# Self-attention on one core: PE gets an order of its own, and ACT copies late probabilities and values

## The chip, the core and the metric

One core of a Trainium2 chip runs the whole program. PE is TensorE (matmuls and transposes), DVE is VectorE, ACT is ScalarE, POOL is GpSimd, and SP issues the DMAs. The metric is the device time of one execution in microseconds; lower is better. The span of a profile runs from its first to its last instruction.

## The reference, cut to what matters

A decoder block in float32: self-attention, cross-attention and a quantised feed-forward part, one behind the other, each with its residual. Only the self-attention is touched. It has 16 sequences of 224 tokens, 512 channels and 16 heads of 32:

```python
qkv = (layernorm(x) @ Wqkv.T).reshape(b, n, 3, H, dh)       # b=16, n=224, H=16, dh=32
q_rot, k_rot = _rotate(q, cos, sin), _rotate(k, cos, sin)
scores = einsum('bhqd,bhkd->bhqk', q_rot, k_rot) / sqrt(dh) + decay_bias
scores = where(causal, scores, -inf)
attn = softmax(scores, axis=-1)
out = einsum('bhqk,bhkd->bhqd', attn, v)
x = x + out.transpose(0, 2, 1, 3).reshape(b, n, d) @ Wo.T
```

## The kernel before

`self_attention` (L221) works on one sequence, here called a batch, at a time, and in it on four groups of four heads. One batch and group is a **slot**; slots 0 to 3 make a batch. Queries go in two halves of 112; the first sees 112 keys, the second 224. Matmuls of precise operands are split into a high and a low part and take three passes (`split_matmul`, L63), so that a PSUM result that feeds a matmul is written out twice: its high part by ACT, the rest (the low part) by DVE.

Three things overlap in a slot. For its own group: the scores (`scores`, L449; three PSUM tiles of three passes), bias and row maxima (`maxima`, DVE, L641), exponentials (`exponents`, ACT, L537). For the group of the slot before: reciprocals of the sums (DVE, L656) and the division (`divide`, POOL, L704). For the group two slots back: the probabilities are turned by PE in three steps t0, t1, t2 (`turn_prob`, L459): t0 and t1 turn the part that both halves of the queries share (`early`), t2 the part that only the second half sees (`late`). The results are copied out of two PSUM banks that alternate, `early` by ACT (`early_prob`, L546), `late` by DVE (`late_prob`, L661); t2 takes the bank of t0. Then PE weighs the values (`weigh_values`, w0, L478), which needs both copies, and ACT and DVE write the high and the low part of the result (L555, L669).

Between these stand **pieces** p0 to p5, given for each slot in the table `PIECES`: `qk` turns queries and keys of the next group (one PSUM tile; ACT and DVE write high and low parts); `pr` 0 to 5 are the projections of the next batch, each twelve matmuls of 512 columns (0 to 3 are rotated by DVE and POOL into queries and keys, 4 and 5 are the values, which DVE copies, `copy_v`, L621); `wo` 0 and 1 are the output projection of the batch before, with its residual on DVE; `va`, `no`, `xt` are variance, normalising and turning of the x of two batches ahead. `qk`, `pr`, `wo`, `w0` and `xt` share three PSUM banks in rotation: a piece waits until the tile three pieces back has been read.

The order in a slot is one list, `ORDER`, which every engine walks (`walk`, L311), doing the items that concern it: S scores, m maxima, r reciprocals, e exponents. Each engine takes its instructions in that order, and semaphores hold it where data or a buffer is missing; `proj_read` tells PE that a projection has been read. Batch 0 is written out, batches 1 to 12 are a hardware loop of six turns of two batches, and the last three are written out again.

Of the kernel before, what the change touches and what calls it, by code (L numbers as in the profile page):

```python
# [18 lines left out]
TQ = SEQ // 2  # L19
# [14 lines left out]
def at(b, per, n):  # L34

    return b * per + n
# [184 lines left out]
def self_attention(nc, ident, x, wqkv_t, wo_t, theta_base, log_xi, pi_gate, e_gate, x1, NB=BATCH):  # L221
# [5 lines left out]
    with semaphores(nc) as new_semaphore, ExitStack() as ctx:  # L227
# [6 lines left out]
        def sem(name):  # L234
            return new_semaphore("a_" + name)
# [38 lines left out]
        x_in, res_in, x1_out = sem("x_in"), sem("res_in"), sem("x1_out")  # L274
        var_done, root_done, norm_done = sem("var_done"), sem("root_done"), sem("norm_done")
        xt_done, xt_high, xt_low = sem("xt_done"), sem("xt_high"), sem("xt_low")
        proj_done, proj_read = sem("proj_done"), sem("proj_read")
        rot_done = sem("rot_done")
        qkt_done, qkt_high, qkt_low = sem("qkt_done"), sem("qkt_high"), sem("qkt_low")
        score_done, score_read = sem("score_done"), sem("score_read")  # L280
# [7 lines left out]

        ORDER = "S m r p0 t0 t1 t2 e p1 w0 p2 p3 p4 p5".split()
        PIECES = [[("qk", 1), ("pr", 0), ("pr", 1), None, None, None],
# [3 lines left out]


        BANK = {}
        for g in range(AG):
# [8 lines left out]
        def bank_of(*item):  # L308
            return shared_bank[BANK[item]]

        def walk(b, g, par, ahead, back, do):  # L311

            pb, pg, pp = (b, g - 2, par) if g >= 2 else (b - 1, g + 2, 1 - par)
            for o in ORDER:
                kind, n = o[0], int(o[1:] or 0)
                if kind == "p":
                    if PIECES[g][n] is None or PIECES[g][n][0] not in do:
                        continue
                    kind, n = PIECES[g][n]
                    if kind == "wo":  # L320
                        if back:
                            do["wo"](b - 1, n, 1 - par)
                    elif kind == "qk" and n:
                        do["qk"](b, n, par)
                    elif kind in ("va", "no", "xt"):
                        if ahead > 1:
                            do[kind](b + 2, n, par)
                    elif ahead:
                        do[kind](b + 1, n, 1 - par)
                elif kind not in do:  # L330
                    continue
                elif kind in "tw":
                    if g >= 2 or back:
                        do[kind](pb, pg, n, pp)
                elif kind == "r":
                    if g or back:
                        do["r"](*((b, g - 1) if g else (b - 1, AG - 1)))
                else:
                    do[kind](b, g)
# [54 lines left out]
        def _(pe):  # L394
# [9 lines left out]
            def released(item, b):  # L404

                kind, n = item[0], item[1]
                if kind == "w":
                    return pv_low, at(b, 4, n + 1)
                if kind == "qk" and n:
                    return qkt_low, at(b, 4, n + 1)  # L410
                return {"xt": (xt_low, at(b + 2, 2, n + 1)), "pr": (proj_read, at(b + 1, 6, n + 1)),
                        "qk": (qkt_low, at(b + 1, 4, 1))}[kind]

            def turn_x(f, q, par):
# [7 lines left out]
            def project(f, n, par):  # L422

                q, part = n % 2, n // 2
                pe.wait_ge(xt_low, at(f, 2, 2))
                bank = take_bank(("pr", n), proj_read, at(f, 6, n + 1))
                for k in range(KD):
                    m = split_matmul(pe, bank[0:TQ, 0:D], [t[:, k, q * TQ:(q + 1) * TQ] for t in xnt],
                                     [t[:, k, part * D:(part + 1) * D] for t in wqkv], k == 0, k == KD - 1)
                m.then_inc(proj_done, 1)  # L430
# [47 lines left out]
            def weigh_values(b, g, n, par):  # L478

                pe.wait_ge(early_done, at(b, 8, 2 * g + 2))  # L480
                pe.wait_ge(late_done, at(b, 4, g + 1))
                pe.wait_ge(proj_read, at(b, 6, 6))
                bank = take_bank(("w", g, n), pv_low, at(b, 4, g + 1))
                for h in range(GH):
                    r, d = slice(h * ADH, (h + 1) * ADH), slice(g * P + h * ADH, g * P + (h + 1) * ADH)
                    pe.matmul(bank[r, 0:SEQ], v[par][:, 0, d], early[:, h, :], start=True, stop=False)
                for h in range(GH):
                    r, d = slice(h * ADH, (h + 1) * ADH), slice(g * P + h * ADH, g * P + (h + 1) * ADH)
                    m = pe.matmul(bank[r, TQ:SEQ], v[par][:, 1, d], late[:, h, :], start=False, stop=True)
                m.then_inc(pv_done, 1)  # L490

            def slot(b, g, par, ahead, back):
                if g == 0 and back and not (isinstance(b, int) and b > NB - 3):
                    for item, bank in BANK.items():
                        if not (item[0] == "w" and item[1] >= 2) and item[0] != "wo":
                            held[bank] = released(item, b - 1)
                walk(b, g, par, ahead, back, do)

            do = {"S": scores, "t": turn_prob, "w": weigh_values, "xt": turn_x, "pr": project, "qk": turn_qk, "wo": output}

# [12 lines left out]
        def _(act):  # L513
# [29 lines left out]
                        act.activation(prob[g][:, h, c], prob[g][:, h, c], ACT.Exp, bias=neg_max[:, q, h:h + 1],  # L543
                                       scale=SCALE, accum_out=total[:, q, h:h + 1]).then_inc(exp_done, 1)

            def early_prob(b, g, n, par):  # L546
                if n == 2:
                    return
                act.wait_ge(turn_done, at(b, 12, 3 * g + n + 1))
                wait(act, pv_done, at(b, 4, g))  # L550
                bank = turn_bank[(3 * g + n) % 2]
                act.activation(early[:, 2 * n:2 * n + 2, :], bank[0:TQ, 0:2 * SEQ].rearrange("p (h k) -> p h k", h=2),
                               ACT.Copy).then_inc(early_done, 1)

            def high_attn(b, g, n, par):  # L555
                act.wait_ge(pv_done, at(b, 4, g + 1))
                act.activation(attnt[par][0][:, g, :], bank_of("w", g, n)[:, 0:SEQ], ACT.Copy).then_inc(pv_high, 1)

            do = {"e": exponents, "t": early_prob, "w": high_attn, "no": root_guess, "xt": high_x, "qk": high_qk}

            def slot(b, g, par, ahead, back):
                walk(b, g, par, ahead, back, do)

            def last():
                par = (NB - 1) % 2
                for g in (AG - 2, AG - 1):
                    for n in range(2):
                        early_prob(NB - 1, g, n, par)
                    high_attn(NB - 1, g, 0, par)

            act.preload_act_table_set("natural_log_exp_and_others")
# [3 lines left out]
        def _(dve):  # L575
# [25 lines left out]
            def rotate(f, n, par):  # L601
# [8 lines left out]
                s = sin[:, q, :, :].rearrange("p h f -> p (h f)")  # L610
                dve.tensor_tensor(a, src, c[:, :, None].broadcast_to([TQ, D // 2, 2]), ALU.mult)
                dve.scalar_tensor_tensor(r[:, :, 0], src[:, :, 1], -1.0, s, ALU.mult, ALU.mult)
                dve.tensor_tensor(r[:, :, 1], src[:, :, 0], s, ALU.mult).then_inc(proj_read, 1)

            def projection(f, n, par):
                if n < 4:
                    rotate(f, n, par)
                else:
                    copy_v(f, n - 4, par)

            def copy_v(f, q, par):  # L621
                dve.wait_ge(proj_done, at(f, 6, 4 + q + 1))
                dve.tensor_copy(v[par][:, q, :], bank_of("pr", 4 + q)[0:TQ, 0:D]).then_inc(proj_read, 1)

            def low_qk(b, g, par):
                i, bank = g % 2, bank_of("qk", g)
# [31 lines left out]
                wait(dve, prob_done, at(b, 8, 2 * g))  # L658
                dve.reciprocal(inv_total[:, :, :], total[:, :, :]).then_inc(recip_done, 1)  # L659

            def late_prob(b, g, n, par):  # L661
                if n < 2:
                    return
                dve.wait_ge(turn_done, at(b, 12, 3 * g + 3))
                wait(dve, pv_done, at(b, 4, g))
                bank = turn_bank[(3 * g + 2) % 2]
                dve.tensor_copy(late[:, :, :], bank[0:TQ, 0:GH * TQ].rearrange("p (h k) -> p h k", h=GH)).then_inc(late_done, 1)

            def low_attn(b, g, n, par):  # L669
                dve.wait_ge(pv_high, at(b, 4, g + 1))  # L670
                dve.tensor_tensor(attnt[par][1][:, g, :], bank_of("w", g, n)[:, 0:SEQ], bits(attnt[par][0][:, g, :]),
                                  ALU.subtract).then_inc(pv_low, 1)

            do = {"m": maxima, "r": reciprocals, "t": late_prob, "w": low_attn, "va": variance, "no": normalise, "xt": low_x,
                  "pr": projection, "qk": low_qk, "wo": residual}

            def slot(b, g, par, ahead, back):
                walk(b, g, par, ahead, back, do)

            def front0():  # L680

# [2 lines left out]
            def last():  # L684
                par = (NB - 1) % 2
                reciprocals(NB - 1, AG - 1)
                for g in (AG - 2, AG - 1):
                    late_prob(NB - 1, g, 2, par)
                    low_attn(NB - 1, g, 0, par)
                for q in range(NQ):  # L690
                    residual(NB - 1, q, par)
# [4 lines left out]
        def _(pool):  # L696
            def add_rotated(f, n, par):
                if n >= 4:
                    return
                i = n % 2  # L700
                pool.wait_ge(proj_read, at(f, 6, n + 1))
                pool.tensor_tensor(qk[par][:, n // 2, n % 2, :], rot_a[:, i, :], rot_b[:, i, :], ALU.add).then_inc(rot_done, 1)

            def divide(b, g):  # L704
# [7 lines left out]
            do = {"r": divide, "pr": add_rotated}  # L712

            def slot(b, g, par, ahead, back):
                walk(b, g, par, ahead, back, do)

            steps(pool, lambda: first(do), slot, lambda: divide(NB - 1, AG - 1), lambda: None)

# [1745 lines left out]
```

## Time and profile before

| | us |
|---|---|
| runs before: median (lowest to highest of 3) | 3903.27 (3901.8 to 3903.59) |
| the profiled execution | 3898.35 |
| its span | 3896.7 |
| self-attention in it, from the first turn of x to the last output | 56 to 962 |
| batches 1 to 14 of it | 767.85 |

Over the span PE is busy for 3200.0 us (82%), DVE for 2538.7, ACT for 1908.0 and POOL for 1301.8; the granted clock of TensorE is 0.939 in the mean. A row of the timeline reads: start, time taken, engine, line, operation, out<-in, count, and in brackets how long the engine had been idle before it and what ended that. "issue" means that the profile shows nothing that it waited for. Matmuls are pipelined: a row's time is longer than the distance to the next.

### The profile page before, as it was taken

To read this page: it belongs to the slowest core of one execution; us is meant where nothing else is said; L and a number is where in the kernel's file an instruction comes from. 1 tells how busy PE (TensorE), PEld (TensorE's weight loads), DVE (VectorE), ACT (ScalarE), POOL (GpSimd) and SP (SyncE) were. 2 spreads that over 40 slices of the span, in tenths; PEclk is the share of its full clock that TensorE was granted. 3 is DMA by queue.
4 is the path that set the end of the run, shared out by engine and by line. 5 is a ranking of instruction groups with operands and counts; after the bars stand their busy time and mean duration, and the time that the engine had idled before them with its cause. 6 is when DMAs were issued, how large, how long until landed. Compare 5 with 4: busy or idle time off the path is not lost. (4 is left out here: it accounts for less than half of the span.)

```text
span 3896.7 us, 58050 instructions
## 1 busy us (share of the span) xinstructions
PE 3200.0 (82%) x17440; PEld 2337.0 (60%) x17440; DVE 2538.7 (65%) x4417; ACT 1908.0 (49%) x4369; POOL 1301.8 (33%) x1166
## 2 busy tenths in 40 slices
PE   3777787786894999999999999999981999991499
PEld 2555565664673666666666666666651887870387
DVE  5666666675664666666666666666666665777853
ACT  2544444454443544444445445444443434776763
POOL 2222222222342555555555555555550110000000
PEclk9899999998996999999999999999995999995799
DMA  1000100001333111111111111111105455788874
GB/s 58 21 19 29 29 25 18 29 24 45 104 120 88 40 39 38 44 44 36 42 44 42 43 30 44 44 39 32 41 10 199 152 160 180 259 283 328 291 257 152
DMA packets 289061, 342.91 MB, mean 88 GB/s; under 512 B 137760, under 2 KB 162336, under 8 KB 287776
## 3 DMA queue, kind: packets, MB, share of 16 engines
q1 hardware_dynamic: 284608, 320.40, 26.2%
q0 software_dynamic: 4320, 20.97, 1.4%
q8 instruction: 55, 0.90, 0.1%
q14 instruction: 78, 0.64, 0.1%
HBM read 228.04 MB, written 113.25 MB: 88 GB/s over the span
## 5 line engine op out<-in xcount | busy, mean ns | idle before, releaser
L1541 POOL TENSOR_TENSOR b_summed<-b_summed,b_expo 125x448 f32<-125x448 f32 x512 | 606.1, 1184 | 389.8 <-ACT b_expo L1367 366.8
L1455 DVE TENSOR_REDUCE b_neg_max<-b_max 112x1 fp32r<-112x750 f32 x512 | 479.8, 937 | 384.6 <-PE b_max L1258 382.7
L1367 ACT ACTIVATE b_expo<-b_score 125x448 f32<-125x448 f32 x768 | 405.1, 542 | 523.9 <-PE b_score L1278 512.2
L1258 PE MATMUL b_max<-b_k_split,b_q_twice 128*112 128x512 f32 (+1 forms) x1024 | 299.8, 374 | 78.2 <-DVE b_neg_max L1455 77.8
L1292 PE MATMUL b_pv<-b_expo,b_v 125*64 125x224 f32 x3072 | 348.0, 362 | 0.0
L709 POOL TENSOR_TENSOR a_prob<-a_prob,a_inv_total 112x448 f32<-112x448 f32 (+1 forms) x128 | 164.7, 1308 | 477.5 <-DVE a_inv_total L659 477.5
L1278 PE MATMUL b_score<-b_q_twice,b_k_split 128*125 128x448 f32 x768 | 296.6, 386 | 28.6 <-ACT b_expo L1367 28.5
L1278 PE MATMUL b_score<-b_q_max,b_k_max 128*125 128x448 f32 x768 | 281.6, 367 | 0.0
L1258 PEld LDWEIGHTS b_max<-b_k_split,b_q_twice 128*112 128x112 f32 x1024 | 146.5, 176 | 222.3 <-DVE b_neg_max L1455 152.6
L1292 PEld LDWEIGHTS b_pv<-b_expo,b_v 125*64 125x64 f32 x3072 | 198.3, 136 | 114.8 <-issue 48.3
L67 PE MATMUL d_prod<-f_wd_high,f_d_ot_high 128*128 128x512 f32 x336 | 132.7, 395 | 140.4 <-DVE f_d_ot_low L2366 140.4
L543 ACT ACTIVATE a_prob<-a_prob,a_neg_max 112x112 f32<-112x112 f32 (+1 forms) x512 | 215.2, 424 | 48.3 <-DVE a_inv_total L659 46.0
L67 PE MATMUL b_piece<-b_wkv_high,b_cpair_high 128*125 128x512 f32 x384 | 154.5, 402 | 42.1 <-POOL b_cpair_low L1522 39.7
L531 ACT ACTIVATE a_qt_high<-a_shared 128x224 fp32r<-128x224 f32 x64 | 22.9, 358 | 335.4 <-PE a_shared L437 335.4
L1950 ACT ACTIVATE f_g_out<-g_prod 128x512 f32<-128x512 f32 x168 | 100.0, 595 | 175.0 <-PE g_prod L69 173.8
L1278 PEld LDWEIGHTS b_score<-b_q_twice,b_k_split 128*125 128x125 f32 x768 | 143.1, 186 | 69.4 <-ACT b_expo L1367 40.6
L1541 POOL TENSOR_TENSOR b_summed<-b_expo 125x448 f32<-125x448 f32 x128 | 148.1, 1157 | 106.9 <-ACT b_expo L1367 106.8
L67 PE MATMUL a_shared<-a_wqkv_high,a_xnt_high 128*112 128x512 f32 x384 | 175.1, 456 | 5.9 <-DVE a_kpad_low L631 3.1
L1338 ACT ACTIVATE b_kv<-b_piece 125x512 f32<-125x512 f32 x96 | 57.4, 598 | 246.2 <-PE b_piece L69 246.2
L1460 DVE TENSOR_TENSOR b_q_max<-b_piece,b_own_tile 4x448 fp32r<-4x448 f32 x128 | 78.3, 612 | 137.3 <-PE b_piece L1265 135.2
L68 PE MATMUL a_shared<-a_wqkv_high,a_xnt_low 128*112 128x512 f32 x384 | 164.1, 427 | 0.0
L69 PE MATMUL a_shared<-a_wqkv_low,a_xnt_high 128*112 128x512 f32 x384 | 162.2, 422 | 0.0
(303 smaller groups left out, 8613.8 us busy)
## 6 DMA issues: line engine op xcount, KB each, us to landing
b_q<-qn SPq DMA_DIRECT2D x512, 56.0 KB, 2.0
b_craw<-in_ctx_t_dram SPq DMA_DIRECT2D x96, 250.0 KB, 2.8
gate<-f_g_out SPq DMA_DIRECT2D x84, 256.0 KB, 2.0
f_g_in<-gate SPq DMA_DIRECT2D x42, 512.0 KB, 3.8
up<-f_g_out SPq DMA_DIRECT2D x84, 256.0 KB, 2.2
f_o_u<-up SPq DMA_DIRECT2D x42, 512.0 KB, 9.1
f_d_p<-gated SPq DMA_DIRECT2D x72, 256.0 KB, 4.4
f_d_u<-up SPq DMA_DIRECT2D x72, 256.0 KB, 4.7
```

What stands on the lines that cost most here:

```text
L67: pe.matmul(out, sh, mh, start=start, stop=False)
L68: pe.matmul(out, sl, mh, start=False, stop=False)
L69: return pe.matmul(out, sh, ml, start=False, stop=stop)
L543: act.activation(prob[g][:, h, c], prob[g][:, h, c], ACT.Exp, bias=neg_max[:, q, h:h + 1], scale=SCALE, accum_out=total[:, q, h:h + 1]).th ...
L709: pool.tensor_tensor(pr[:, :, c0:c1], pr[:, :, c0:c1], inv_total[:, q, :, None].broadcast_to([TQ, GH, c1 - c0]), ALU.mult).then_inc(prob_d ...
L1258: m = pe.matmul(max_bank[0:TQ, c0:c1], q_twice[:, h, q * TQ:(q + 1) * TQ], k_split[:, j, c0:c1], start=True, stop=True)
L1278: m = pe.matmul(bank, keys[:, j, cols], queries[:, 2 * u:2 * u + 2, :].rearrange("p h t -> p (h t)"), start=i == 0, stop=i == 1)
L1292: m = pe.matmul(pv_bank[u % 2][h * XD:(h + 1) * XD, 0:SEQ], v[:, t, j, :], expo[place(u, t)][:, h * SEQ:(h + 1) * SEQ], start=t == 0, stop ...
L1367: act.activation(expo[place(u, t)][:, :], score_bank[t % 2][0:CW, 0:2 * SEQ], ACT.Exp).then_inc(exp_done, 1)
L1455: dve.tensor_reduce(neg_max[:, s:s + 1], max_bank[0:TQ, 0:CTX], AX.X, ALU.max, negate=True).then_inc(max_done, 1)
L1541: pool.tensor_tensor(summed[u % 2][:, :], first_[:, :], second[:, :], ALU.add).then_inc(summed_done, 1)
L1950: act.activation(out[n % 4][:, :], prod_bank[n % 4][:, :], ACT.Copy).then_inc(copied, 1)
```

## The change

Each engine now walks a list of its own: PE and POOL `ORDER`, DVE `DVE_ORDER`, ACT `ACT_ORDER`. In PE's list piece p1 stands between t1 and t2, and p2 and p3 ahead of w0; `PIECES` is filled so that each slot has one long piece in each of the two places. `no` moves from slot 2 to slot 3, `va` within slot 2. ACT makes the late copy, between the early copies and the exponents, and the copy of values, behind the exponents. `proj_read` becomes two semaphores: `rot_read` (DVE has read a projection that is rotated) and `v_done` (ACT has copied values).

```diff
-        ORDER = "S m r p0 t0 t1 t2 e p1 w0 p2 p3 p4 p5".split()
-        PIECES = [[("qk", 1), ("pr", 0), ("pr", 1), None, None, None],
-                  [("qk", 2), ("pr", 2), ("pr", 3), None, None, None],
-                  [("qk", 3), ("va", 0), ("pr", 4), ("no", 0), ("wo", 0), None],
-                  [("qk", 0), ("wo", 1), ("pr", 5), None, ("xt", 0), ("xt", 1)]]
-
+        ORDER = "S m r p0 t0 t1 p1 t2 e p2 p3 w0 p4 p5".split()
+        DVE_ORDER = "S m r p0 p6 p1 p2 p3 w0 p4 p5".split()
+        ACT_ORDER = "S m r p0 t0 t1 p6 t2 e p1 p2 p3 w0 p4 p5".split()
+        PIECES = [[("qk", 1), ("pr", 0), ("pr", 1), None, None, None, None],
+                  [("qk", 2), ("pr", 2), ("pr", 3), None, None, None, None],
+                  [("qk", 3), ("pr", 4), ("va", 0), ("wo", 0), None, None, None],
+                  [("qk", 0), ("wo", 1), ("pr", 5), None, ("xt", 0), ("xt", 1), ("no", 0)]]
...
-        def walk(b, g, par, ahead, back, do):
+        def walk(order, b, g, par, ahead, back, do):
...
-                bank = take_bank(("pr", n), proj_read, at(f, 6, n + 1))
+                bank = take_bank(("pr", n), *((rot_read, at(f, 4, n + 1)) if n < 4 else (v_done, at(f, 2, n - 3))))
...
-                pe.wait_ge(proj_read, at(b, 6, 6))
+                pe.wait_ge(v_done, at(b, 2, 2))
...
-            def early_prob(b, g, n, par):
-                if n == 2:
-                    return
+            def turned_prob(b, g, n, par):
                 act.wait_ge(turn_done, at(b, 12, 3 * g + n + 1))
                 wait(act, pv_done, at(b, 4, g))
                 bank = turn_bank[(3 * g + n) % 2]
+                if n == 2:
+                    act.activation(late[:, :, :], bank[0:TQ, 0:GH * TQ].rearrange("p (h k) -> p h k", h=GH), ACT.Copy).then_inc(late_done, 1)
+                    return
                 act.activation(early[:, 2 * n:2 * n + 2, :], bank[0:TQ, 0:2 * SEQ].rearrange("p (h k) -> p h k", h=2),
                                ACT.Copy).then_inc(early_done, 1)
+
+            def copy_v(f, n, par):
+                if n < 4:
+                    return
+                act.wait_ge(proj_done, at(f, 6, n + 1))
+                act.activation(v[par][:, n - 4, :], bank_of("pr", n)[0:TQ, 0:D], ACT.Copy).then_inc(v_done, 1)
...
-            def copy_v(f, q, par):
-                dve.wait_ge(proj_done, at(f, 6, 4 + q + 1))
-                dve.tensor_copy(v[par][:, q, :], bank_of("pr", 4 + q)[0:TQ, 0:D]).then_inc(proj_read, 1)
...
-            def late_prob(b, g, n, par):
-                if n < 2:
-                    return
-                dve.wait_ge(turn_done, at(b, 12, 3 * g + 3))
-                wait(dve, pv_done, at(b, 4, g))
-                bank = turn_bank[(3 * g + 2) % 2]
-                dve.tensor_copy(late[:, :, :], bank[0:TQ, 0:GH * TQ].rearrange("p (h k) -> p h k", h=GH)).then_inc(late_done, 1)
```

PE in slot 2 (second batch of a loop turn), before, from the turn of queries and keys to the first matmuls of the projection of values. `a_shared` is a tile in one of the three rotating banks, `a_turn` one of the two turn banks:

```order
L437 MATMUL a_shared<-ident,a_qk 128x112 x4
...
L472 MATMUL a_turn<-ident,a_prob 112x112 x8
L43 REGISTER_ALU
L475 MATMUL a_turn<-ident,a_prob 112x112 x4
L486 MATMUL a_shared<-a_early,a_v 32x224 x4
L489 MATMUL a_shared<-a_late,a_v 32x112 x4
L43 REGISTER_ALU
L67 MATMUL a_shared<-a_wqkv_high,a_xnt_high 112x512
```

The same place now (of each piece of twelve matmuls its first three):

```order
L438 MATMUL a_shared<-ident,a_qk 128x112 x4
...
L473 MATMUL a_turn<-ident,a_prob 112x112 x8
...
L67 MATMUL a_shared<-a_wqkv_high,a_xnt_high 112x512
L68 MATMUL a_shared<-a_wqkv_high,a_xnt_low 112x512
L69 MATMUL a_shared<-a_wqkv_low,a_xnt_high 112x512
...
L476 MATMUL a_turn<-ident,a_prob 112x112 x4
L67 MATMUL a_shared<-a_wo_high,a_attnt_high 112x512
...
L487 MATMUL a_shared<-a_early,a_v 32x224 x4
L490 MATMUL a_shared<-a_late,a_v 32x112 x4
```

The projection has moved from behind the weighing of values to ahead of the third turn, and half of the output projection from behind it to ahead of the weighing.

ACT in slot 3, before, from the split of the keys to the end of the loop's turn:

```order
L534 ACTIVATE a_kpad_high<-a_shared 32x224 x4
L549 REGISTER_ALU
L552 ACTIVATE a_early<-a_turn 112x448
...
L543 ACTIVATE a_prob,a_total<-a_prob,a_neg_max 112x112 x4
L543 ACTIVATE a_prob,a_total<-a_prob,a_neg_max 112x224 x4
L557 ACTIVATE a_attnt_high<-a_shared 128x224
L522 ISA
L43 ISA
L524 ACTIVATE a_xnt_high<-a_shared 128x4x112
```

And now:

```order
L554 ACTIVATE a_early<-a_turn 112x448
L518 REGISTER_ALU
L519 ACTIVATE a_root<-a_var 112x2
L520 ACTIVATE a_root<-a_root 112x2
L552 ACTIVATE a_late<-a_turn 112x448
L544 ACTIVATE a_prob,a_total<-a_prob,a_neg_max 112x112 x4
L544 ACTIVATE a_prob,a_total<-a_prob,a_neg_max 112x224 x4
L560 REGISTER_ALU
L561 ACTIVATE a_v<-a_shared 112x512
L565 ACTIVATE a_attnt_high<-a_shared 128x224
```

The late copy and the root now stand between the early copies and the exponents, and the copy of values between the exponents and the high part of the result; behind that follow the high parts of x, as before.

## Rows read from the trace of the kernel before

**Rows 1.** Stages: start:end, us; busy (instructions) by engine; clock; DMA share; GB/s.

```profile
139.32:907.17 767.85, 608.36 (x3747) 460.12 (x3746) 520.53 (x1166) 375.98 (x1398) 216.13 (x168) 0.93 0.09 25
416.65:468.07 51.42, 42.48 (x272) 32.26 (x270) 37.33 (x85) 26.88 (x101) 15.44 (x12) 0.97 0.09 27
468.07:529.77 61.70, 44.90 (x271) 33.77 (x270) 37.58 (x85) 26.96 (x101) 15.43 (x12) 0.89 0.08 23
1300.00:1400.00 100.00, 91.91 (x542) 62.19 (x539) 68.72 (x104) 47.93 (x101) 53.94 (x49) 1.00 0.17 42
```

**Rows 2.** PE's waits in batches 1 to 14: who waited for whom, us, times, longest.

```profile
PE a_turn L475 <- ACT a_early L552: 90.6, 56, 1.6
PE a_shared L486 <- DVE a_late L667: 34.4, 5, 7.8
PE a_shared L486 <- issue: 34.3, 14, 2.5
```

**Rows 3.** The same waits over the whole self-attention, 55 to 962 us.

```profile
PE a_turn L475 <- ACT a_early L552: 99.1, 64, 1.6
...
PE a_shared L486 <- issue: 46.5, 21, 3.1
```

**Rows 4.** Timeline of PE in slot 2 of a plain batch.

```profile
439.96 0.37 PE L67 MATMUL a_score<-a_kpad_high,a_qt_high 128*112 128x448 f32 x1
...
444.75 0.59 PE L475 MATMUL a_turn<-ident,a_prob 112*112 112x112 f32 x4 [1.64 <-ACT a_early L552]
447.81 0.59 PE L486 MATMUL a_shared<-a_early,a_v 112*32 112x224 f32 x8 [2.47 <-issue]
...
449.67 0.63 PE L69 MATMUL a_shared<-a_wqkv_low,a_xnt_high 128*112 128x512 f32 x1
...
451.99 0.39 PE L69 MATMUL a_shared<-a_wqkv_low,a_xnt_high 128*112 128x512 f32 x1
```

**Rows 5.** Timeline of PE in slot 3 of that batch.

```profile
460.85 0.46 PE L67 MATMUL a_shared<-a_wo_high,a_attnt_high 128*112 128x512 f32 x1
...
463.79 0.59 PE L486 MATMUL a_shared<-a_early,a_v 112*32 112x224 f32 x8
```

**Rows 6.** Timeline of ACT in the slot of rows 4.

```profile
442.71 1.41 ACT L534 ACTIVATE a_kpad_high<-a_shared 32x224 fp32r<-32x224 f32 x4
444.15 0.98 ACT L552 ACTIVATE a_early<-a_turn 112x448 f32<-112x448 f32 x2
445.35 0.39 ACT L543 ACTIVATE a_prob<-a_prob,a_neg_max 112x112 f32<-112x112 f32 x1 [0.23 <-DVE a_inv_total L659]
...
448.79 0.36 ACT L557 ACTIVATE a_attnt_high<-a_shared 128x224 fp32r<-128x224 f32 x1
```

**Rows 7.** Timeline of DVE in the slot of rows 4.

```profile
441.52 1.67 DVE L648 TENSOR_TENSOR a_prob<-a_score,a_decay 112x448 f32<-112x448 f32 x3
...
445.48 1.58 DVE L631 TENSOR_TENSOR a_kpad_low<-a_shared,a_kpad_high 32x224 fp32r<-32x224 f32 x4
447.08 0.62 DVE L667 COPY a_late<-a_turn 112x448 f32<-112x448 f32 x1
...
454.30 1.00 DVE L592 TENSOR_SCALAR a_xn<-a_xn,a_moments,a_root 112x512 f32<-112x512 f32 x2
```

**Rows 8.** Timeline of PE and DVE in slot 0 behind a turn of the loop.

```profile
468.07 0.44 PE L67 MATMUL a_score<-a_kpad_high,a_qt_high 128*112 128x448 f32 x1
...
477.47 1.69 DVE L648 TENSOR_TENSOR a_prob<-a_score,a_decay 112x448 f32<-112x448 f32 x3 [7.70 <-issue]
...
484.04 0.98 PE L486 MATMUL a_shared<-a_early,a_v 112*32 112x224 f32 x8 [7.76 <-DVE a_late L667]
```

**Rows 9.** The early copies: ns of one, least, median, most; first and last start.

```profile
L552 ACT ACTIVATE a_early<-a_turn x128: 525/538/544, 114.6 to 950.3; 112x448 f32<-112x448 f32 x128
```

**Rows 10.** From the page's costliest groups: busy us, mean ns, idle before.

```profile
L1338 ACT ACTIVATE b_kv<-b_piece 125x512 f32<-125x512 f32 x96 | 57.4, 598 | 246.2 <-PE b_piece L69 246.2
```

**Rows 11.** DMA queues from 470 to 480 us: packets, MB, share of 16 engines.

```profile
q14 instruction: 3, 0.02, 0.7%
```

More of the change, by code:

```diff
@@ L276, in self_attention @@
         xt_done, xt_high, xt_low = sem("xt_done"), sem("xt_high"), sem("xt_low")
-        proj_done, proj_read = sem("proj_done"), sem("proj_read")
+        proj_done, rot_read, v_done = sem("proj_done"), sem("rot_read"), sem("v_done")
         rot_done = sem("rot_done")
@@ L309, in bank_of @@
             return shared_bank[BANK[item]]
-        def walk(b, g, par, ahead, back, do):
+        def walk(order, b, g, par, ahead, back, do):
             pb, pg, pp = (b, g - 2, par) if g >= 2 else (b - 1, g + 2, 1 - par)
-            for o in ORDER:
+            for o in order:
                 kind, n = o[0], int(o[1:] or 0)
@@ L410, in released @@
                     return qkt_low, at(b, 4, n + 1)
-                return {"xt": (xt_low, at(b + 2, 2, n + 1)), "pr": (proj_read, at(b + 1, 6, n + 1)),
+                return {"xt": (xt_low, at(b + 2, 2, n + 1)), "pr": (rot_read, at(b + 1, 4, n + 1)) if n < 4 else (v_done, at(b + 1, 2, n - 3)),
                         "qk": (qkt_low, at(b + 1, 4, 1))}[kind]
@@ L496, in slot @@
                             held[bank] = released(item, b - 1)
-                walk(b, g, par, ahead, back, do)
+                walk(ORDER, b, g, par, ahead, back, do)
             do = {"S": scores, "t": turn_prob, "w": weigh_values, "xt": turn_x, "pr": project, "qk": turn_qk, "wo": output}
@@ L557, in high_attn @@
                 act.activation(attnt[par][0][:, g, :], bank_of("w", g, n)[:, 0:SEQ], ACT.Copy).then_inc(pv_high, 1)
-            do = {"e": exponents, "t": early_prob, "w": high_attn, "no": root_guess, "xt": high_x, "qk": high_qk}
+            do = {"e": exponents, "t": turned_prob, "w": high_attn, "pr": copy_v, "no": root_guess, "xt": high_x, "qk": high_qk}
             def slot(b, g, par, ahead, back):
-                walk(b, g, par, ahead, back, do)
+                walk(ACT_ORDER, b, g, par, ahead, back, do)
             def last():
@@ L566, in last @@
                 for g in (AG - 2, AG - 1):
-                    for n in range(2):
-                        early_prob(NB - 1, g, n, par)
+                    for n in range(3):
+                        turned_prob(NB - 1, g, n, par)
                     high_attn(NB - 1, g, 0, par)
@@ L612, in rotate @@
                 dve.scalar_tensor_tensor(r[:, :, 0], src[:, :, 1], -1.0, s, ALU.mult, ALU.mult)
-                dve.tensor_tensor(r[:, :, 1], src[:, :, 0], s, ALU.mult).then_inc(proj_read, 1)
+                dve.tensor_tensor(r[:, :, 1], src[:, :, 0], s, ALU.mult).then_inc(rot_read, 1)
             def projection(f, n, par):
@@ L617, in projection @@
                     rotate(f, n, par)
-                else:
-                    copy_v(f, n - 4, par)
-            def copy_v(f, q, par):
-                dve.wait_ge(proj_done, at(f, 6, 4 + q + 1))
-                dve.tensor_copy(v[par][:, q, :], bank_of("pr", 4 + q)[0:TQ, 0:D]).then_inc(proj_read, 1)
             def low_qk(b, g, par):
@@ L672, in low_attn @@
                                   ALU.subtract).then_inc(pv_low, 1)
-            do = {"m": maxima, "r": reciprocals, "t": late_prob, "w": low_attn, "va": variance, "no": normalise, "xt": low_x,
+            do = {"m": maxima, "r": reciprocals, "w": low_attn, "va": variance, "no": normalise, "xt": low_x,
                   "pr": projection, "qk": low_qk, "wo": residual}
             def slot(b, g, par, ahead, back):
-                walk(b, g, par, ahead, back, do)
+                walk(DVE_ORDER, b, g, par, ahead, back, do)
             def front0():
@@ L687, in last @@
                 for g in (AG - 2, AG - 1):
-                    late_prob(NB - 1, g, 2, par)
                     low_attn(NB - 1, g, 0, par)
@@ L700, in add_rotated @@
                 i = n % 2
-                pool.wait_ge(proj_read, at(f, 6, n + 1))
+                pool.wait_ge(rot_read, at(f, 4, n + 1))
                 pool.tensor_tensor(qk[par][:, n // 2, n % 2, :], rot_a[:, i, :], rot_b[:, i, :], ALU.add).then_inc(rot_done, 1)
@@ L714, in slot @@
             def slot(b, g, par, ahead, back):
-                walk(b, g, par, ahead, back, do)
+                walk(ORDER, b, g, par, ahead, back, do)
             steps(pool, lambda: first(do), slot, lambda: divide(NB - 1, AG - 1), lambda: None)
```

## The prediction

> **What bounds the kernel now.** The change is inside self-attention, the first 962 of 3896.7 us, so I read the waits of that stage before anything of the whole span. The stage runs 16 batches of four slots, one for each group of four heads. Batches 1 to 14 are alike and take 767.85 us; PE is busy for 608.36 of them [rows 1], DVE for 520.53, ACT for 375.98. So PE is the busiest, but it is idle for 159.5 us, and the waits say where: 90.6 us ahead of the third turn L475 (56 times, every slot, 1.62 us each), 34.3 us ahead of the weighing of values L486 (14 times, once a batch, 2.45 us), and 34.4 us ahead of L486 five times more [rows 2]. These three make 159.3: nothing else holds PE.
>
> The timeline shows why. In slot 2 the third turn starts at 444.75 after 1.64 us of waiting for ACT [rows 4]: it writes the PSUM bank that the first turn filled, and ACT copies that bank out (early, from 444.15) only behind the split of the keys (four pieces from 442.71) [rows 6]. Then L486 waits until 447.81 [rows 4] for the late copy, which DVE makes at 447.08 [rows 7], behind its row maxima (from 441.52) and the low parts of the keys (from 445.48). In the other slots a long piece stands between L475 and L486 and hides this: in slot 3 the output projection from 460.85 to 463.79, and L486 follows it without a wait [rows 5].
>
> The five long waits are the turns of the loop over pairs of batches: DVE stands still for 7.70 us ahead of L648 with no engine to wait for, and PE then waits 7.76 us for the late copy [rows 8]. It happens at five of the loop's turns [rows 2].
>
> The clock costs too. After the two gaps of slot 2 PE runs eight or so matmuls at 0.63 us instead of 0.39 [rows 4], 1.2 instead of 2.4 GHz; a plain batch has a granted clock of 0.97 over 51.42 us, a batch with a loop turn 0.89 over 61.70 us [rows 1].
>
> **The change part by part.**
>
> *A long piece between the second and the third turn.* Each slot has two long pieces (a projection, or half of the output projection), some 2.9 us each (460.85 to 463.79 [rows 5]). Now the first of them always stands ahead of the third turn and the second ahead of L486. No matmul is added. Counted from a slot's first score matmul, ACT ends the first early copy at about 4.7 us (444.15 + 0.54, less 439.96 [rows 4, 6, 9]). PE has issued the second turn at 3.0 us (444.75 less the wait of 1.64 and some 0.15 for the last matmul's tail, less 439.96) and now reaches the third at 3.0 + 2.8 = 5.8 us, so the wait of 1.62 us goes, with 1.1 us to spare: **-90.6 us**. What is late next is looked for below.
>
> *The late copy on ACT.* It stands behind the early copies and ahead of the exponentials. Its price is that of the early copy, of the same shape: 0.54 us [rows 9] (DVE needs 0.62 [rows 7]). ACT waits for the third turn, which ends at 6.4 us, copies until 7.0, and only then begins the exponentials, which were free to start at 5.4 (445.35 less 439.96). They take 3.4 us (445.35 to 448.79 [rows 6]), so ACT ends them at 10.4. Queued behind them are the copy of values and the high part of the attention output; the next slot's first need of ACT is 2.4 us into that slot, at about 12.4. So ACT closes with about a microsecond to spare in a slot with a copy of values (below), two without. PE's L486 starts at 9.1, after the late copy's 7.0: the wait of slot 2 goes: **-34.3 us**.
>
> *The copy of values on ACT.* Twice a batch, 112x512; the nearest row has 125x512 in 0.598 us [rows 10]. DVE is relieved of it. It stands behind the exponentials, at 10.4 to 11.0. Who waits: the projection's bank is needed again three pieces later. In slot 3 the copy of the last projection holds the bank of the second turn of x; PE comes to it at about 10.3 and waits until 11.1: **+0.75 us** in 14 batches, **+10.5 us**. In slot 2 the same bank is wanted only in the next slot, and nothing waits.
>
> *Pieces that move with it.* The variance, the normalising and the root of the next x move by a piece or a slot. DVE in slot 3: maxima, keys' low parts until 7.4, then normalising until 9.0 (1.00 us for its two passes [rows 7], 0.6 for the steps of the root), then the residual until 9.7, both ahead of the first turn of x at 10.0, which needs them. I cost this at nothing; the cover is 0.3 us, and if it is gone, each microsecond costs 14 us over the 14 batches. The loads of x that SP issues keep their places and have a slot or more of slack. GpSimd's division needs DVE's reciprocals, which stay at about 5 us, and is used a slot later: nothing.
>
> *The clock.* With the gaps of slot 2 gone, so is its slow stretch: 0.03 x 51.42 = 1.5 us a batch, **-21 us**. That PE keeps the clock when it is dense is shown by the cross-attention stage: 91.91 of 100 us busy at a granted clock of 1.00 [rows 1].
>
> *The loop turn.* Its price is not fixed by any row, since both loops change length: counted in the built programs, DVE's goes from 268 to 244 instructions, ACT's from 273 to 301 (with the readings of its sums). In each turn 3 packets of instructions are fetched within 10 us of DVE's halt [rows 11]; today DVE with 268 halts and ACT with 273 does not, so length alone doesn't decide. Three outcomes. (a) Nobody halts: 0. (b) ACT takes over a halt of 6.9 us, from about 1 us into slot 0: keys' high part 5.4 us late, first early copy at 10.1 instead of 4.7, third turn held by 10.1 - 5.8 = 4.3 us. (c) DVE halts as now: PE no longer waits for a late copy, but for the bank that DVE's low keys release, 15.1 us into the slot (484.04 less the slot's start at 468.07, less 0.9 for the late copy and its hand-over [rows 8]) against 9.1 without: 6.0 us, and 2.4 us for the slow clock behind it (44.90 against 42.48 us busy [rows 1]), 8.4 in all. Since the instructions leave the engine that halts I take a value between (a) and (b), 2.0 us, without loss of clock: 10 us for five turns in place of 34.4 + 5 x 2.4 = 46.4, **-36 us**; ends 0 and 42. The Trainium skill (Runtime: NRT & Kernel Launch, "Instruction fetch mechanics") says that a taken branch whose target has left the engine's small instruction window must wait for a DMA; the three packets agree. By it a shorter DVE loop may stay resident and a longer ACT loop drop out, which is (b), 21 us in place of my 10.
>
> *First and last batch.* Over the whole stage the two waits are 99.1 and 46.5 us [rows 3], so 8.5 and 12.2 lie outside batches 1 to 14. Batch 0 turns only in its slots 2 and 3, and the last batch has no projections to fill with, but its late copy no longer queues behind DVE's maxima. I take **-8 us**, ends 0 and -20.
>
> *Sum.* -90.6 - 34.3 + 10.5 - 21 - 36 - 8 = -179 us. Cross-check: 608.4 us busy, less 21 and 12 for the clock, plus 10.5 and 10, is 596 against 767.85, -172, and -8 for the ends: -180. The profiled execution took 3898.35 us (span 3896.7), so it becomes about 3718; the median before, 3903.27, is 4.9 us higher, which I carry over: **3723 us**.
>
> **The rivals.**
>
> *The halt stays on DVE* (case c). For it: the halt is DVE's now. Against: DVE's loop gets 24 instructions shorter. 3723 - 10 + 42 = 3755 us.
>
> *ACT becomes the bound.* ACT now runs a chain in each slot: keys, two early copies, a wait for the third turn, late copy, exponentials, values, output. For it: its margin is only about 1 us in slots 2 and 3, and its start hangs on PE. Against: 376 + 14 x (4 x 0.54 + 2 x 0.6) = 423 of some 596 us busy. If the chain is longer by 1.7 us than I count, each slot grows by 0.7: 56 x 0.7 = 39 us, 3762 us.
>
> *The change doesn't do what it says*: the piece ahead of the third turn waits itself, for its bank or for x, so that half of the 90.6 us comes back, and the slow clock of slot 2 with it: 3723 + 45 + 21 = 3789 us. Against it: each bank's release, followed three pieces back, comes before PE wants it, but for the one I counted; the closest is the 0.3 us above.
>
> *Slower: the clock.* If denser work made PE run at the lower of its two levels, the work of a batch, about 41 us, would take up to twice as long. The average batch takes 767.85 / 14 = 54.8 us now, 42.6 in my sum; it becomes slower when over 12.2 us, 30% of the work, runs at the lower level. All of it would give 14 x (42.6 + 41 - 54.8) = 403 us more than now, and at half of it 3903 + 14 x (42.6 + 20.5 - 54.8) = 4019 us. Against it: the row of cross-attention at 1.00, and that the slow stretches here follow gaps. The Trainium skill (TensorE: Matmul & The Clock Gate, "What's actually happening") says that the throttled state is the default and that activity releases it, which the rows bear out.
>
> **How the numbers follow.** Forecast 0.68 (3690 to 3745); halt stays on DVE 0.12; ACT bound 0.13; half filled 0.04; slower 0.03. For the range: all ends good, 3723 - 10 (no halt) - 10.5 (no wait for the bank) - 12 (the ends) = 3690, which I don't expect together; 3695 to 3780 holds the forecast and the first two rivals. A difference under 0.2%, 8 us, is about what a measurement of this kernel can't tell from none. Faster 0.95, same 0.02, slower 0.03.
>
> **What would show it.** The wait ahead of the third turn should be gone but in the last batch, likewise the 2.45 us ahead of L486; a plain batch should take 41 to 43 us at a granted clock of 1.00, its slots about 10 us, slot 3 about 11.5 with a wait of 0.5 to 1 us ahead of the second turn of x, released by ACT's copy of values. The late copy should be about 0.54 us on ACT. At the loop's turns either ACT or nobody should halt, PE losing under 5 us. I am wrong if PE waits ahead of L486 or ahead of a projection in each slot, if the slots are near 11 us with ACT as releaser, or if the clock is not 1.00 in plain batches.

## The result and the profile after

| | before | after |
|---|---|---|
| median (lowest to highest of 4) | 3902.53 (3899.4 to 3903.59) | 3690.74 (3687.76 to 3695.44) |
| profiled execution | 3898.35 | 3688.69 |
| its span | 3896.7 | 3687.0 |

The ratio of the runs is 0.946 (95% interval 0.9443 to 0.9476): 5.4% faster. The prediction was 3723 us with a range from 3695 to 3780; the time lies 4 us under the range and 32 us under the forecast.

First the windows of the kernel after, in the form of [rows 1]: batches 1 to 14, a plain batch, a batch behind a loop turn, the pieces ahead of and behind them, and all stages behind self-attention.

```profile
127.76:701.01 573.25, 564.92 (x3747) 432.98 (x3745) 479.82 (x1082) 407.23 (x1479) 216.53 (x168) 1.00 0.12 33
415.67:456.69 41.02, 40.49 (x271) 31.02 (x270) 34.74 (x80) 29.39 (x107) 15.46 (x12) 1.00 0.13 35
456.69:497.80 41.11, 40.48 (x269) 30.93 (x269) 34.55 (x78) 29.04 (x106) 15.47 (x12) 1.00 0.11 33
55.00:127.76 72.76, 56.07 (x281) 42.83 (x281) 44.96 (x106) 30.46 (x110) 17.99 (x14) 0.93 0.05 13
701.01:755.00 53.99, 38.81 (x268) 28.61 (x264) 24.93 (x55) 30.42 (x108) 12.86 (x10) 0.87 0.09 28
760.96:3687.00 2926.04, 2492.00 (x13152) 1803.30 (x13152) 1910.89 (x3028) 1464.46 (x2755) 1039.37 (x930) 0.94 0.34 108
```

The same stretches of the kernel before:

```profile
55.00:139.32 84.32, 60.48 (x281) 45.09 (x281) 47.81 (x110) 27.74 (x104) 18.06 (x14) 0.86 0.04 11
907.17:962.00 54.83, 39.72 (x265) 29.55 (x263) 29.45 (x61) 25.78 (x97) 12.87 (x10) 0.88 0.09 26
967.54:3896.70 2929.16, 2491.47 (x13152) 1802.27 (x13152) 1911.23 (x3028) 1464.50 (x2755) 1040.15 (x930) 0.94 0.34 108
```

With 767.85 of [rows 1] the differences are -194.6 us in batches 1 to 14, -11.6 in batch 0 and ahead of it, -0.8 in the last batch, and -3.1 in stages that the change doesn't touch; with +0.4 between the stages that is the -209.7 of the spans. In batches 1 to 14 PE's busy time falls by 43.4 us at a granted clock of 1.00, and its idle time from 159.5 to 8.3.

PE's waits there, beside [rows 2], and ACT's:

```profile
PE a_shared L420 <- DVE a_xres L641: 5.1, 13, 0.4
PE a_turn L476 <- ACT a_early L554: 1.4, 3, 0.6
PE a_shared L420 <- ACT a_v L561: 0.2, 1, 0.2
```

```profile
ACT a_qt_high L532 <- issue: 17.6, 5, 3.8
```

The 90.6 us ahead of the third turn are down to 1.4, and both waits ahead of the weighing are gone. DVE no longer halts at the loop's turns; ACT does, for 3.5 us each. The timeline of PE in slot 3 and in slot 0 behind a turn (in place of [rows 5, 8]):

```profile
450.99 0.55 PE L476 MATMUL a_turn<-ident,a_prob 112*112 112x112 f32 x4
...
455.42 1.24 PE L420 MATMUL a_shared<-ident,a_xn 112*128 112x112 f32 x8 [0.41 <-DVE a_xres L641]
456.69 0.46 PE L67 MATMUL a_score<-a_kpad_high,a_qt_high 128*112 128x448 f32 x1
...
462.84 0.59 PE L476 MATMUL a_turn<-ident,a_prob 112*112 112x112 f32 x4
...
466.13 0.59 PE L487 MATMUL a_shared<-a_early,a_v 112*32 112x224 f32 x8
466.84 0.46 PE L67 MATMUL a_score<-a_kpad_high,a_qt_high 128*112 128x448 f32 x1
```

And of ACT in the same stretch (in place of [rows 6]):

```profile
451.58 0.55 ACT L552 ACTIVATE a_late<-a_turn 112x448 f32<-112x448 f32 x1 [0.84 <-PE a_turn L476]
452.02 0.38 ACT L544 ACTIVATE a_prob<-a_prob,a_neg_max 112x112 f32<-112x112 f32 x1
...
455.37 0.58 ACT L561 ACTIVATE a_v<-a_shared 112x512 f32<-112x512 f32 x1
455.85 0.34 ACT L565 ACTIVATE a_attnt_high<-a_shared 128x224 fp32r<-128x224 f32 x1
...
460.55 0.36 ACT L532 ACTIVATE a_qt_high<-a_shared 128x224 fp32r<-128x224 f32 x1 [3.30 <-issue]
```

PE goes from one piece to the next but for 0.41 us ahead of the turns of x and a gap inside that row (eight turns take 1.24 us here): the second four wait for the bank that the copy of values leaves at 455.95. Behind the loop's turn ACT stands idle for 3.30 us, in part of which it would have waited for PE, and slot 0 takes 10.15 us (456.69 to 466.84); plain slots take 9.8 by the starts of their scores.

### The profile page after: what moved, and what is told of

It is laid out like the page before. It is cut to its first block and busy times, and to the rows that moved or that the text cites. A ratio compares the mean times of both kernels' runs of the same rounds, so it can differ in the third digit from the quotient of the medians.

```text
span 3687.0 us, 58045 instructions
## 1 busy us (share of the span) xinstructions
PE 3151.8 (85%) x17440; PEld 2307.7 (63%) x17440; DVE 2490.0 (68%) x4321; ACT 1946.6 (53%) x4465; POOL 1301.3 (35%) x1166
## 5 line engine op out<-in xcount | busy, mean ns | idle before, releaser
L67 PE MATMUL a_shared<-a_wqkv_high,a_xnt_high 128*112 128x512 f32 x384 | 158.8, 414 | 4.4 <-DVE a_rot_b L621 3.1
L67 PEld LDWEIGHTS d_prod<-f_wd_high,f_d_ot_high 128*128 128x128 f32 x336 | 63.5, 189 | 155.8 <-DVE f_d_ot_low L2359 143.1
L1521 POOL TENSOR_TENSOR b_square<-b_kv 125x256 f32<-125x256 f32 x96 | 58.9, 613 | 271.3 <-ACT b_kv L1331 157.8
L68 PE MATMUL b_piece<-b_wkv_high,b_cpair_low 128*125 128x512 f32 x384 | 152.5, 397 | 0.0
```

Source lines behind the costliest of these rows:

```text
L67: pe.matmul(out, sh, mh, start=start, stop=False)
L68: pe.matmul(out, sl, mh, start=False, stop=False)
```

## The experiments

Theory: the pieces ahead of the third turn and of the weighing give most of the gain, and the copies on ACT matter only because they take the halt from DVE. Rivals: the copies are the gain; the halt belongs to the loop's turn or to the loads of x. Each of the first two kernels does one half of the change alone.

**Copies alone.** The lists of before, with DVE and ACT doing the copies as in the change:

```diff
+        ORDER = "S m r p0 t0 t1 t2 e p1 w0 p2 p3 p4 p5".split()      # and PIECES of before
+        DVE_ORDER = "S m r p0 p1 w0 p2 p3 p4 p5".split()
+        ACT_ORDER = ORDER
```

> Both copies on ACT as in the changed kernel, but PE, POOL and DVE keep the order and the pieces of before. Theory (the filled gap ahead of the third turn is most of the gain): the 90 us ahead of the third turn stay; the wait ahead of L487 in slot 2 shrinks from 2.45 to about 0.4 us, since the late copy no longer queues behind DVE's maxima (28 us), its slow clock goes with it (20 to 28 us), and DVE no longer halts at the loop's turns (some 30 us): 3815 us, between 3790 and 3850. Rival (the copies are the main part, the order only rides on them): under 3750 us.

3827.73 us, ratio 0.9809 (0.9793 to 0.9826). PE's waits in its batches 1 to 14, and a plain batch:

```profile
PE a_turn L476 <- ACT a_early L554: 98.7, 56, 3.2
PE a_shared L487 <- issue: 9.5, 14, 0.7
```

```profile
289.69:337.79 48.10, 40.96 (x271) 31.30 (x270) 33.70 (x78) 29.31 (x108) 15.44 (x12) 1.00 0.10 29
```

As the theory has it: the third turn waits as before, and more behind ACT's halts (3.2 us); the weighing waits for 0.7 instead of 2.45; with the gap, the slow clock of slot 2 is gone. This holds for batches without a loop's turn ahead of them; behind a turn, where ACT halts, a batch has a granted clock of 0.91 (235.15 to 289.69 us). In the plain batch PE waits ahead of the third turn in every slot and is still granted 1.00, so these waits alone did not cost the clock. The copies alone give a third of the gain, and none of it from the third turn.

**Order alone.** Both copies go back to DVE, the late one behind the low parts of the keys:

```diff
-        DVE_ORDER = "S m r p0 p6 p1 p2 p3 w0 p4 p5".split()
+        DVE_ORDER = "S m r p0 t2 p6 p1 p2 p3 w0 p4 p5".split()
+            def late_prob(b, g, n, par):      # as before, on DVE; copy_v likewise
```

> PE's new order and pieces, but DVE makes both copies again (late behind the low parts of the keys). Theory: plain slots stay at 9.8 us, the two waits in plain batches are gone, slot 3 loses its wait for ACT's copy of values; DVE's loop is long again and halts at its turns, and PE loses 6 to 8 us at each of five: 3722 us, between 3710 and 3735. Rival (PE needs the copies on ACT: DVE's late copy comes too late for L487): a wait ahead of L487 in each slot, slots of 10.5 us and more, over 3760 us.

3718.39 us, ratio 0.9534 (0.9519 to 0.955). In batches 1 to 14, PE's only long wait and DVE's halt:

```profile
PE a_shared L487 <- DVE a_late L665: 26.7, 5, 5.5
```

```profile
DVE a_prob L646 <- issue: 32.9, 5, 6.7
```

The order alone gives 183 us. DVE's late copy is in time everywhere but behind its own halt.

**The halt by itself.** Ten tiny memsets, in the kernel before and in the order alone:

```diff
+            for i in range(10):
+                dve.memset(pad[:, i:i + 1], 0.0)
             steps(dve, front0, slot, last, own.restart)
```

> The kernel before with ten tiny memsets on DVE ahead of its work, nothing else. Theory (DVE halts at a loop's turn because the place of its loop in the program makes it fetch the start anew; ten instructions further on it need not): no halt of DVE, no 7.8 us waits of PE, slots 0 all at 11.65 us: 5 x 9.4 = 47 us less, 3855 us. Rival (the halt belongs to the loop's turn itself, or to the loads of x that run at the same time): no change, 3902 us.

3859.34 us, ratio 0.9891 (0.9874 to 0.9907), 42.5 us less than before. All of PE's waits in batches 1 to 14:

```profile
PE a_turn L476 <- ACT a_early L553: 90.5, 56, 1.6
PE a_shared L487 <- issue: 34.7, 15, 2.5
```

DVE has no wait on "issue" there any more. The loads of x and the work of the loop's turn are unchanged, so neither is the halt by itself; it goes when the loop lies ten instructions further on. The instruction packets go with it. Queue 14 over the whole execution, in the kernel before and in this one:

```profile
q14 instruction: 78, 0.64, 0.1%
q14 instruction: 53, 0.43, 0.0%
```

The 25 packets that are gone are five for each of the five turns; between 300 and 700 us, inside the loop, this kernel fetches none on that queue, the kernel before 18. The other runs agree: those in which an engine halts have 78 packets or more, those without a halt 53 or 54.

> As the run with the order alone, and ten tiny memsets on DVE ahead of its work. Theory: no halt, so the copies' place is worth nothing by itself: 3682 to 3692 us, level with the changed kernel or up to 10 us faster (no wait for ACT's copy of values in slot 3). Rival (ACT's copies are worth something beyond the halt): 3700 us and more.

3682.19 us, ratio 0.9437 (0.9421 to 0.9452). Run again on one chip with the changed kernel:

> PE's new order with both copies on DVE and ten tiny memsets on DVE, once more, beside the changed kernel on one chip. Theory: 8 us under the changed kernel, 3682 us, since PE waits for nothing in batches 1 to 14. Rival (the difference was that of two chips): equal.

> The changed kernel once more, for the comparison on one chip: 3691 us.

3681.21 us, ratio 0.9434 (0.9421 to 0.9447), against 3696.16 us, 0.9472 (0.9459 to 0.9485) for the changed kernel. The order with both copies on DVE, and its loop ten instructions further on, is the fastest version: 15 us under the changed kernel, more than the 8 expected. In batches 1 to 14 the traces differ by 12.4 us (574.09 and 561.66): 8.8 in slots 3, as expected, and 3.5 in the slots behind a turn, where ACT no longer halts. PE is busy in all but 0.2 us of these batches; the second row is a plain batch:

```profile
127.37:689.03 561.66, 561.43 (x3748) 433.40 (x3746) 522.79 (x1165) 372.30 (x1397) 216.45 (x168) 1.00 0.12 34
328.32:368.69 40.37, 40.31 (x272) 31.02 (x270) 37.68 (x85) 26.95 (x101) 15.46 (x12) 1.00 0.13 36
```

**Which of the two copies costs it.** The copy of values back on DVE, the late copy left on ACT:

```diff
-            do = {... "w": high_attn, "pr": copy_v, "no": root_guess, ...}
+            do = {... "w": high_attn, "no": root_guess, ...}      # copy_v on DVE
```

> The changed kernel with the copy of values back on DVE, the late copy left on ACT. Theory (only the copy of values, behind the exponents, costs PE anything: it holds the bank of the second turn of x): slot 3 takes 10.6 to 10.9 us instead of 11.3 to 11.6, 14 x 0.65 = 9 us less, 3682 us; neither loop lies so that it has to be fetched anew, so no halt. Rival (the late copy on ACT is what costs 8 us beside the order alone): 3690 us, slot 3 unchanged.

3685.31 us, ratio 0.9443 (0.943 to 0.9456); the interval lies below that of the changed kernel on the same chip. Slot 3 takes 10.7 to 11.0 us by the starts of the scores, and PE again waits for nothing:

```profile
128.75:691.95 563.20, 562.98 (x3748) 433.41 (x3746) 496.08 (x1109) 393.95 (x1452) 216.71 (x168) 1.00 0.12 34
```

Slot 3 is 0.56 us shorter than in the changed kernel, 7 us in 13 batches (batch 14 turns no x); another 3.5 us come from ACT, which doesn't halt here. So the copy of values on ACT costs some 0.56 us a batch. The late copy on ACT costs little: beside the order alone with its memsets, batches 1 to 14 take 1.5 us more, and the medians differ by 4 us, with intervals that overlap.

**ACT's halt.** Tiny copies on ACT in the preparation of the tables, where it waits for DVE anyway: 50 or 34 of them in the changed kernel, 38 in the kernel before.

```diff
+            for i in range(50):
+                act.activation(pad[:, i:i + 1], gates[:, 0, 0:1], ACT.Copy)
             act.wait_ge(wrap_done, 2)
```

> The changed kernel with 50 tiny copies on ACT in the preparation of its tables, nothing else. Theory (the halt has moved to ACT, and goes when ACT's loop lies elsewhere): no idle of 3.3 us on ACT ahead of L533 at the turns, no wait of PE ahead of the third turn in batches 1 to 14 (1.4 us now); the time falls by 2 to 3 us only, not to be told from the changed kernel's, 3688 us. Rival (the halt at the turn is ACT's own work of starting a loop): the 3.3 us stay.

3691.34 us, ratio 0.9461 (0.9447 to 0.9476), not to be told from the changed kernel. ACT's halts are gone, and the wait ahead of the third turn with them; PE's batches 1 to 14 take 570.54 us instead of 573.25:

```profile
129.19:699.73 570.54, 563.85 (x3748) 433.37 (x3746) 479.18 (x1082) 406.78 (x1479) 216.52 (x168) 1.00 0.12 33
```

> The changed kernel with 34 tiny copies on ACT in the preparation of its tables: ACT's loop begins just ahead of the end of a block of instructions. Theory: ACT has to wait for two blocks at a turn instead of one, halts for 6 to 8 us instead of 3.3, and PE then waits about 4 us ahead of the third turn, as priced in the prediction's case (b): 20 to 30 us more than the changed kernel with its slow clock, 3712 to 3722 us. Rival (a halt of ACT is hidden in any case): 3691 us.

3705.48 us, ratio 0.9495 (0.9479 to 0.9511): slower than the changed kernel, as expected, but by 9 to 15 us (against its two medians, 3696.16 and 3690.74) instead of 20 to 30. The interval overlaps that of the changed kernel's second measurement; in the traces batches 1 to 14 take 587.15 us, 13 to 14 more than in the changed kernel's two. PE and ACT, in batches 1 to 14:

```profile
PE a_turn L479 <- ACT a_early L557: 11.1, 5, 3.0
```

```profile
ACT a_kpad_high L538 <- issue: 13.8, 5, 2.9
ACT a_qt_high L535 <- issue: 3.6, 1, 3.6
```

ACT now halts a second time, inside the split of the keys, 2.8 us each; at four of the five turns the trace puts the first one down to ACT's wait for PE. PE's share is 2.2 us a turn, and slots 0 behind a turn take 11.8 to 13.8 us, in part with a slow clock. The rival (always hidden) falls; the size was expected too large.

> The kernel before with 38 tiny copies on ACT in the preparation of its tables, so that the 273 instructions of ACT's loop lie as those of DVE's do in the kernel before: a few in one block of instructions, the rest in three more. Theory (place, not length): ACT, which doesn't halt in the kernel before, now halts for 5 to 7 us at each turn, beside DVE; since DVE halts anyway, the time changes by under 10 us. Rival (the moved copies, that is the length of ACT's loop, make it halt): ACT doesn't halt.

A single execution took 3897.51 us, against a median of 3902.45 for the kernel before. ACT, between 130 and 910 us, and queue 14 over the whole execution:

```profile
ACT a_early L555 <- issue: 9.2, 5, 2.1
ACT a_qt_high L534 <- issue: 5.2, 2, 2.7
q14 instruction: 103, 0.84, 0.1%
```

The kernel before has no such row for ACT, and 78 packets: 25 more are fetched, again five for each turn. So ACT's loop of 273 instructions halts too where it lies so; its length alone is not the cause. The pieces are shorter than expected, at most 2.1 and 2.7 us; the rest would lie inside its wait for PE, which the trace doesn't separate.

## Why the prediction missed, step by step

The waits that were to go went. Two terms of the sum failed by their size, the loop turn and the clock, and nearly all sizes were off to the same side. Of the 32 us, 8 to 10 lie at the loop's turns, 10 in the plain batches (7 in PE's busy time, 3 in the copy of values), 4 in the first and last batch, 3 in stages that the change doesn't touch, and 3 in the step from the profiled execution to the median (4.9 us before, 2.1 now); the rest is spread.

- *A long piece ahead of the third turn, -90.6*: 90.6 became 1.4, and the 1.4 belongs to the loop's turns. Right. *The late copy, -34.3*: gone; the copy took 0.547 us, predicted as 0.54. Right, but the copy's move to ACT was not needed: the order alone removes the wait, with the copy on DVE.
- *The copy of values, +10.5*: 7 us by the run with the copy back on DVE. The path was in part another one. The trace puts 5.1 us of PE's wait to the residual (the place whose cover I gave as 0.3 us), 0.2 to the copy, and the rest stands inside a merged row. The residual is late because of slot 2, where I had said that nothing waits: there the copy of values stands on ACT ahead of the high part of the result, DVE waits for that, and its maxima of slot 3 begin 1.56 us into the slot (446.70 less 445.14) instead of 1.09 with the copy on DVE (401.41 less 400.32); PE's wait then goes too. DVE in the changed kernel, at the start of slot 3 and at its residual:

```profile
446.40 0.39 DVE L665 TENSOR_TENSOR a_attnt_low<-a_shared,a_attnt_high 128x224 fp32r<-128x224 f32 x1 [1.07 <-ACT a_attnt_high L565]
454.58 0.69 DVE L641 TENSOR_TENSOR a_xres<-a_shared,a_xres 112x512 f32<-112x512 f32 x1
```

- *The loop turn, -36*: a step that failed, by its size. I took 2.0 us for each turn, between nobody's halt and a full halt of ACT, 10 in all. ACT does halt, case (b), but for 3.5 us instead of 6.9, and in part while it would have waited for PE: the slots behind a turn exceed 9.81 by 0.3 to 0.8 us, 2.7 us in all. Before, they exceeded a plain slot 0 (11.66) by 46.9 us, so the term is -44. The reason I gave for my value, that instructions leave the engine that halts, doesn't decide: DVE with 268 instructions and ten memsets doesn't halt, ACT with 301 and 50 copies doesn't, ACT with 273 and 38 does. That the halt left DVE and became short was in part luck. Case (c), priced at 42, was measured with the order alone: 3718.39 less 3682.19 is 36 us.
- *The clock, -21*: the other step that failed. PE's busy time fell by 43.4 us where I had 33 with the loop's turns. A plain batch fell from 42.48 to 40.49, 2.0 us and not 1.5, that is 28 us in 14. The copies alone show the parts: with a clock of 1.00 and PE's old order a plain batch is busy for 40.96, so 1.52 is the clock, as I had it, and 0.47 goes with the waits. Busy time falls as waits go: 40.96 with five in a plain batch, 40.49 with one and the gap in the row of x, 40.31 in the order alone with memsets, with none. It fits that a wait leaves the tail of the last matmul exposed and counted as busy: t0 and t1 take 0.93 us ahead of a wait, and a piece that follows without one starts 0.70 after them (I argue this; no run isolates it). I had read "busy" as work.
- *First and last batch, -8*: -12.4, of which 11.6 lie ahead of batch 1. Another 3.1 us came from stages that the change doesn't touch.
- *The range* gave the clock's term no width, and cut the good ends at 3695 because they would hardly fall together. They did not all fall: the turns gave 7 of their 10 us, the copy of values 3 of 10.5, the ends 4 of 12. The rest came from the 7 us of the clock's term and from the two items of 3 us above, for which the range had no room. The 4 us under the range are of the size of the difference between the changed kernel's two medians (3690.74 and 3696.16); the 32 us under the forecast are not.

The rivals: the halt didn't stay on DVE; ACT didn't become the bound (it waits for PE ahead of every late copy); the pieces don't wait; the clock rose to 1.00. The Trainium skill (Runtime: NRT & Kernel Launch, "Instruction fetch mechanics") says that a taken branch whose target isn't in the engine's instruction window has to wait for a DMA fetch of it. The traces agree in that halts and instruction packets at the turns come and go together, with 3 packets between 456 and 464 us in the changed kernel, around the turn at 456.69. What I drew from it for lengths, that a shorter loop may stay and a longer one drop out, doesn't decide by itself, as said above.

## What to carry to other kernels

A short wait in PE's order, repeated in each slot, could be filled here by moving long independent pieces into it. With both copies on DVE and no halt this cost nothing elsewhere, and it brought more than the waits shown: PE's busy time fell too, with the waits themselves, and with the slow clock behind the longest of them (2.45 us in slot 2). Ask of each half of a change what it does alone: here the order gave 183 us, and the copies beside it only moved a halt that ten memsets remove. Give each term of a sum a width in the range, those too that look read off a row: the clock's had none, and was off by 7 us.

## What was not expected of the hardware

Whether an engine stood still at the turns of a hardware loop changed with a few instructions ahead of the loop, at unchanged work. On DVE, halts of 6.8 us in the mean went with ten memsets, 42.5 us of 3902 in the kernel before. On ACT, halts of 3.3 to 3.8 us went with 50 copies, and 34 copies added a second one of 2.8 us. Each halt goes with instruction packets fetched at the turn, five for each engine that halts, and the runs without a halt fetch none on that queue at these turns. That the loop's place in blocks of instructions decides fits this; how the blocks are kept was not measured.
